# Fold stage: neighbour rows in two buffers per chunk (even and odd taps), reloaded 32 partitions at a time; the base made in the distance stage and added by TensorE

**Trace summary.** One profiled execution on the slowest core, in us unless ns is written; L12 is line 12 of the kernel. 1 busy time (PEld: TensorE's weight loads), 2 busy tenths in 40 slices (PEclk: granted clock), 3 DMA queues, 4 the chain that ended last, 5 costly groups with the idle time before them and its releaser, 6 DMA issues.

```text
span 18581.3 us, 190937 instructions
## 1 busy us (share of the span) xinstructions
PE 15043.2 (81%) x75288; PEld 9717.2 (52%) x75288; DVE 10827.4 (58%) x17451; ACT 5833.5 (31%) x9328; POOL 4230.3 (23%) x2149
## 2 busy tenths in 40 slices
PE   8987789877898778987789777898778977789777
PEld 3575445743457444574445743457434574345743
DVE  7625776257662576625767257672576725767257
ACT  3332333323333233332233322333223332233322
POOL 0013500135001350013500135001350013500135
PEclk9878898788987888878889788897888978889788
DMA  2154321643216432164321643216432164321633
GB/s 69 57 164 106 82 45 55 169 103 81 47 53 169 103 82 47 54 168 105 80 47 54 170 104 79 46 54 175 100 80 45 54 176 99 80 44 54 183 96 78
DMA packets 1101932, 1698.71 MB, mean 91 GB/s; under 512 B 43298, under 2 KB 967330, under 8 KB 1100964
## 3 DMA queue, kind: packets, MB, share of 16 engines
q1 hardware_dynamic: 1049764, 1434.08, 29.1%
q0 software_dynamic: 51200, 251.73, 5.7%
HBM read 1282.98 MB, written 402.66 MB: 91 GB/s over the span
## 4 chain that ended last, share of the span: by engine, by line
PE 57%; DMA 20%; DVE 15%; issue 5%; POOL 1%; ACT 1%; SPq 1%; POOLq 0%; DVEq 0%; ACTq 0%
DMA arena<-x_normed,idxb 17%; PE bank L1174 16%; PE bank L1269 9%; DVE arena L1081 8%; PE bank L1195 6%; PE bank L1196 6%; PE bank L1227 5%; PE bank L1208 5%; DVE arena L1092 4%; PE bank L1255 1%; PE bank L1311 1%; PE bank L1236 1%; DMA arena<-x_normed 1%; PE bank L1237 1%; PE bank L1239 1%
## 5 line engine op out<-in xcount | busy, mean ns | idle before, releaser
L1311 PE MATMUL bank<-arena,cst 128*128 128x380 f32 x9120 | 3757.5, 563 | 1785.9 <-DVE arena L1092 1785.6
L1311 PEld LDWEIGHTS bank<-arena,cst 128*128 128x128 f32 x9120 | 1955.5, 222 | 3156.2 <-DVE arena L1092 1969.2
L933 DVE SCALAR_TENSOR_TENSOR arena<-arena,dwt 128x512 f32<-128x512 f32 x5376 | 3594.2, 747 | 0.0
L1081 DVE SCALAR_TENSOR_TENSOR arena<-arena,small 128x1520 f32<-128x1520 f32 (+2 forms) x1152 | 2492.5, 2203 | 1607.1 <-DMA arena<-x_normed,idxb 1525.9
L827 ACT ACTIVATE arena<-arena 128x1520 f32<-128x1520 f32 (+2 forms) x1152 | 1672.2, 1453 | 4571.6 <-DVE arena L1081 4524.5
L1174 PE MATMUL bank<-arena,diag 128*128 128x512 f32 x6912 | 3061.0, 597 | 0.0
L605 POOL DMA_INDIRECT arena<-x_normed,idxb x1024 | 1770.4, 1729 | 2676.2 <-DVE arena L1081 2520.9
L579 POOL TENSOR_TENSOR arena<-arena 128x384 f32<-128x384 f32 x512 | 505.6, 997 | 8148.5 <-ACT arena L783 8047.1
L1269 PE MATMUL bank<-arena 126*120 126x216 f32 x9728 | 1866.2, 353 | 581.6 <-ACT arena L792 394.0
L1174 PEld LDWEIGHTS bank<-arena,diag 128*128 128x128 f32 x6912 | 1279.9, 189 | 1775.1 <-issue 1775.1
L1092 DVE SCALAR_TENSOR_TENSOR arena<-arena 128x1520 bf16<-128x1520 f32 (+2 forms) x1152 | 2089.2, 1848 | 89.9 <-ACT arena L827 88.2
(11 more groups left out here) (155 smaller groups left out, 13049.4 us busy)
## 6 DMA issues: line engine op xcount, KB each, us to landing
arena<-x_normed SPq DMA_DIRECT2D x384, 756.0 KB
arena<-in_x SPq DMA_DIRECT2D x36, 3072.0 KB, 17.6
v_pieces<-arena SPq DMA_DIRECT2D x128, 768.0 KB, 3.3
arena<-v_pieces SPq DMA_DIRECT2D x192, 512.0 KB, 17.9
arena<-in_x SPq DMA_DIRECT2D x128, 768.0 KB, 5.9
x_rows<-arena SPq DMA_DIRECT2D x128, 768.0 KB, 4.3
arena<-x_rows SPq DMA_DIRECT2D x32, 3072.0 KB, 18.0
x_normed<-arena SPq DMA_DIRECT2D x32, 3072.0 KB, 14.7
```

The source lines that it names most:

```text
L933: ins = nc.vector.scalar_tensor_tensor(a, tap(t, j), dwt[:, t, j:j + 1], a, ALU.mult, ALU.add)
L1081: nc.vector.scalar_tensor_tensor(rows(yy[n % 2])[:, r0:r1, kj:kj + WM], a, ck[:, k:k + 1], z, ALU.mult, ALU.mult).then_inc(S["y_ready"], 1)
L1311: last = mm(dst, wgt, rows(src)[:, a:z, kj:kj + WM], start=False, stop=(k == 8), skip_group_check=True)
```

**Old kernel.**

| what | value |
|---|---|
| profiled execution, its own time | 18583.21 us |
| its span in the trace | 18581.3 us |
| PE busy | 15043.2 us (81%) |
| DVE busy | 10827.4 us (58%) |
| ACT busy | 5833.5 us (31%) |
| POOL busy | 4230.3 us (23%) |
| DMA queue q0 (gathers) | 251.73 MB, 51200 packets |
| DMA queue q1 (all other transfers) | 1434.08 MB, 1049764 packets |
| mean granted TensorE clock | 0.851 |

**Task.**

```python
# per image: v = gn(x) flat, read as feature [C=128, H=192, W=192]-like planes, 16 groups of 8 channels
motif = the 9 shifted windows (taps) of every channel          # [16 groups, 9, 8, L]
d2 = sq[..., :, None] + sq[..., None, :] - 2.0 * gram           # distances inside a group and tap
nn_idx = argmin(d2 with the diagonal at inf, axis=-1)
u_max = max(nn_idx); c_max = count(nn_idx == u_max)
motif_nn = motif[u_max]                                         # one neighbour per group and tap
term = floor(motif * motif_nn * c_max / 8)
out_ser = motif * (batch index != 0) + term
out = zeros; for each of 9 taps: out[shifted window] += out_ser[tap]   # the fold
x = x + out
```

**Change tried.** Each chunk gets two neighbour buffers, `ha` for taps 0, 2, 4, 6, 8 and `hb` for taps 1, 3, 5, 7. Both are filled whole at first; from then on tap k+2 is gathered into the buffer that tap k has left, 32 partitions per gather. GpSimd keeps only gathers. The base is made in GRAM by VectorE from the normalised quarter (times count plus the standard deviation, plus the mean), stored over x1 in memory, loaded back in FOLD into `fb`, and added in PSUM by four matmuls per chunk with the identity; ScalarE copies the sum to `fm`, which is stored. The quarters of GRAM share fewer buffers, and their loads, stores and the next image's loads stand elsewhere in SyncE's order. VectorE also makes the second table of addresses, and the statistics of the next image end after group 15 in place of 14; the last two chunks no longer end on VectorE (`finish` is gone).

```diff
-        idxb = sb("idxb", [MG, 9, NF], U32)
+        idxb = sb("idxb", [128, NF], U32)
+        idxr = sb("idxr", [2 * MG, 7, NF], U32)
...
-        xs = [arena[:, o:o + QUARTER].rearrange("p (r c) -> p r c", c=C) for o in (14016, 20784, 26928, 33072)]
+        xs = [arena[:, o:o + QUARTER].rearrange("p (r c) -> p r c", c=C) for o in (20784, 26928, 20784, 33072)]
...
         ff = ring(4, CF)
-        fx = ring(4, CF)
-        hh = ring(4, HF)
+        fb = ring(2, CF)
+        ha = ring(4, HF)
+        hb = ring(4, HF)
         yy = ring(2, CF)
         zz = ring(4, CF)
         gg = [a.bitcast(BF16) for a in ring(4, CF // 2)]
         fm = ring(2, CF)
-        ou = ring(2, CF)
...
+                load_x1_quarter(1)
...
+                def store_base(i):
+                    sp.wait_ge(S[f"base_ready{i}"], 1)
+                    sp.dma_start(pairs(x1d, 16 * i, 16), quarter(i)).then_inc(S[f"base_stored{i}"], 16)
...
                 store_quarter(0)
-                sp.wait_ge(S["stored"], 16)
                 sp.wait_ge(S["fk_padded"], 2)
                 for g in range(MG):
-                    if g == 2:
-                        load_x1_quarter(1)
-                        load_x1_quarter(2)
-                    if g == 3:
-                        store_quarter(1)
-                    if g in (4, 8, 12):
-                        sp.wait_ge(S["stored"], 4 * g + 16)
+                    if g % 4 == 0:
+                        sp.wait_ge(S[f"xn_stored{g // 4}"], 16)
                     if g >= 2:
                         sp.wait_ge(S["r_done"], g - 1)
                     for ki in range(3):
                         sp.dma_start(fk[g % 2][0:HM, 8 * ki:8 * ki + 8, 2:2 + C],
                                      planes[ki:ki + HM, 8 * g:8 * g + 8, :]).then_inc(S[f"fk_loaded{g % 2}"], 16)
-                    if g in (4, 5):
-                        store_quarter(g - 2)
+                    if g == 1:
+                        store_quarter(1)
+                    if g == 2:
+                        store_quarter(3)
+                        store_base(0)
+                    if g == 3:
+                        sp.wait_ge(S["base_stored0"], 16)
+                        load_x1_quarter(2)
+                    if g == 4:
+                        store_base(1)
+                    if g == 6:
+                        store_quarter(2)
                     if g == 7:
-                        sp.wait_ge(S["stored"], 64)
-                    if g in (7, 8, 10, 12):
-                        i = (7, 8, 10, 12).index(g)
-                        if i >= 2:
-                            sp.wait_ge(S["next_read"], i - 1)
-                        load_quarter(xnext, i, next_loaded)
+                        store_base(3)
+                    if g == 8:
+                        store_base(2)
+                        sp.wait_ge(S["base_stored1"], 16)
+                        load_quarter(xnext, 0, next_loaded)
+                    if g == 9:
+                        sp.wait_ge(S["base_stored2"], 16)
+                        load_quarter(xnext, 1, next_loaded)
+                    if g in (11, 13):
+                        i = (11, 13).index(g)
+                        sp.wait_ge(S["next_read"], i + 1)
+                        load_quarter(xnext, 2 + i, next_loaded)
...
+                def load_base(n):
+                    sp.dma_start(fb[n % 2], x1in[n]).then_inc(S[f"fb_loaded{n % 2}"], 16)
...
-                    more = n + 2 < NF
-                    if more:
-                        sp.wait_ge(S["y_ready"], y_at(n, 0))
-                        if n:
-                            sp.wait_ge(S["base_ready"], n)
+                    if n + 2 < NF:
+                        if n >= 2:
+                            sp.wait_ge(S["y_ready"], y_at(n - 1, 8))
                         load_image(n + 2)
-                        sp.wait_ge(S["y_ready"], y_at(n, 1))
-                        load_x1(n + 2)
+                        load_image(n + 3)
                     if n:
                         store(n - 2)
                         store(n - 1)
-                    if more:
-                        sp.wait_ge(S["y_ready"], y_at(n, 4))
-                        load_image(n + 3)
-                        sp.wait_ge(S["y_ready"], y_at(n, 6))
-                        load_x1(n + 3)
+                    load_base(n)
+                    load_base(n + 1)
...
+                def first_a(n):
+                    if n >= 4:
+                        pool.wait_ge(S["y_ready"], y_at(n - 4, 8))
+                    pool.indirect_dma_start(ha[n % 4], None, src,
+                                            bass.IndirectOffsetOnAxis(ap=idxa[:, n:n + 1], axis=0)).then_inc(S[f"ha_loaded{n % 4}"], 16)
+                def first_b(n):
+                    if n >= 4:
+                        pool.wait_ge(S["y_ready"], y_at(n - 4, 7))
+                    pool.indirect_dma_start(hb[n % 4], None, src,
+                                            bass.IndirectOffsetOnAxis(ap=idxb[:, n:n + 1], axis=0)).then_inc(S[f"hb_loaded{n % 4}"], 16)
+                def following(n, k):
+                    i = 6 - k
+                    h, loaded = (hb, S[f"hb_loaded{n % 4}"]) if k % 2 else (ha, S[f"ha_loaded{n % 4}"])
+                    pool.wait_ge(S["y_ready"], y_at(n, k))
+                    pool.indirect_dma_start(h[n % 4][16 * i:16 * i + 32, :], None, src,
+                                            bass.IndirectOffsetOnAxis(ap=idxr[:, i, n:n + 1], axis=0)).then_inc(loaded, 16)
+                pool.wait_ge(S["r_done"], MG)
+                pool.wait_ge(S["idx_ready"], 1)
+                first_a(0)
+                first_a(1)
                 end_phase(pool, GRAM)
-                def load_neighbours(n, k):
...
-                        pool.indirect_dma_start(hh[n % 4], None, src,
-                                                bass.IndirectOffsetOnAxis(ap=idxa[:, n:n + 1], axis=0)).then_inc(S[f"hh_loaded{n % 4}"], 16)
-                    else:
-                        pool.wait_ge(S["y_ready"], y_at(n, k - 1))
-                        i = 8 - k
-                        pool.indirect_dma_start(hh[n % 4][16 * i:16 * i + 16, :], None, src,
-                                                bass.IndirectOffsetOnAxis(ap=idxb[:, i + 1, n:n + 1], axis=0)).then_inc(S[f"hh_loaded{n % 4}"], 16)
-                def base(n):
-                    pool.wait_ge(S[f"ff_loaded{n % 4}"], 32 * (n // 4 + 1))
-                    if n >= 2:
-                        pool.wait_ge(S[f"out_stored{n % 2}"], 16 * (n // 2))
-                    f, m = rows(ff[n % 4]), rows(fm[n % 2])
...
-                    for a, z, kind in parts:
-                        last = pool.tensor_tensor(m[:, a:z, :], f[:, a:z, :],
-                                                  cnt[:, kind:kind + 1, :].to_broadcast([128, z - a, C]), ALU.mult)
-                    last.then_inc(S["pool_chain"], 1)
-                def base_end(n):
-                    pool.wait_ge(S["pool_chain"], n + 1)
-                    pool.tensor_tensor(fm[n % 2], fm[n % 2], fx[n % 4], ALU.add).then_inc(S["base_ready"], 1)
-                def total(n):
-                    pool.wait_ge(S["base_ready"], n + 1)
-                    pool.wait_ge(S["taken"], n + 1)
-                    pool.tensor_tensor(fm[n % 2], fm[n % 2], ou[n % 2], ALU.add).then_inc(S["out_ready"], 1)
-                load_neighbours(0, 0)
-                load_neighbours(1, 0)
+                first_b(0)
+                first_b(1)
                 for n in range(0, NF, 2):
-                    for k in range(1, 9):
-                        load_neighbours(n, k)
-                        load_neighbours(n + 1, k)
-                        if k in (1, 2) and n:
-                            total(n - 3 + k)
-                        if k in (5, 7) and n + 2 < NF:
-                            load_neighbours(n + 2 + (k - 5) // 2, 0)
-                        if k in (3, 5):
-                            base(n + (k - 3) // 2)
-                        if k in (4, 6):
-                            base_end(n + (k - 4) // 2)
+                    for k in range(7):
+                        following(n, k)
+                        following(n + 1, k)
+                        if k in (0, 2, 4, 6) and n + 2 < NF:
+                            (first_a, first_a, first_b, first_b)[k // 2](n + 2 + k // 2 % 2)
...
                     act.wait_ge(S["summed"], y_at(n, 8))
                     if n >= 2:
-                        act.wait_ge(S["out_ready"], n - 1)
+                        act.wait_ge(S[f"out_stored{n % 2}"], 16 * (n // 2))
                     for q in range(4):
-                        last = nc.scalar.activation(ou[n % 2][:, 384 * q:384 * q + 384], bank[4 * (n % 2) + q][:, 0:384], ACT.Copy)
+                        last = nc.scalar.activation(fm[n % 2][:, 384 * q:384 * q + 384], bank[4 * (n % 2) + q][:, 0:384], ACT.Copy)
...
```

(117 more changed lines are left out.)

31 lines of the change are left out of this document (6 added, 25 removed).

**Estimate beforehand.** VectorE was taken to set the fold's pace, with stops for neighbour rows and TensorE just under full after the change. The sum was 18592 - 1900 (fold) + 360 (distance stage), about 17050 us, range 16600 to 17550.

**Outcome.** Faster: a run takes 3.2% less time than it did.

The changed kernel takes 18000.95 us (17988.9 to 18008.5, four runs) against 18589.51 us before: ratio 0.9683, 95% interval 0.9666 to 0.9700, so 588.6 us or 3.2% less. On a second chip it took 18021.64 against 18520.37 us, ratio 0.9732 (0.9715 to 0.9748): the kernel before differs more from chip to chip than the changed one. The profiled execution took 18006.57 us, its span is 18004.7 us.

A forecast was written before the change was run, and what follows sets the result against it.

The forecast's parts named there:

- A tap costs VectorE 6.9 us, a pair 62 us: Fold: without GpSimd arithmetic, a tap of both chunks costs VectorE 3.51 + 3.39 = 6.9 us, a chunk pair 62 us.
- TensorE just under full: Fold: with shorter bf16 sums and eight more base matmuls, TensorE was estimated at 63 to 65 us per chunk pair.
- A gather now has two taps, 12 us, against the 12.1 us seen, so it is mostly hidden: Fold: two taps, about 13.8 less 1.8 us, would mostly hide a 12.1 us gather, though gathered bytes nearly double.
- A small bubble between pairs, 70 us: Fold: base matmuls and ScalarE's copy-out cause a small bubble between chunk pairs, so some 70 us per pair.
- The distance stage gives back 45 us per image, because SyncE waits in order: Distance stage: SyncE waits for base stores, so group loads come late; 45 us per image, 360 us in all, longer tail included.
- The way to slower: Fold: doubled gather traffic stretches gathers to about 24 us, a pair to 116 us, the kernel near 20000 us; slower 0.04.

**Why the prediction had the direction right and the size wrong.**

The forecast was 17050 us, a range of 16600 to 17550, by a fold 30 us shorter per chunk pair (240 us per image, taken as 1900 us in all) and a distance stage 45 us longer per image (360 us). Measured were 18001 us, a fold 166 us shorter, a distance stage 78 us longer and stages ahead 14 us longer per image. So of the 951 us between the two, 574 are the fold's, 263 the distance stage's and 114 those of the stages ahead, for which nothing was forecast.

**Main cause of the outcome.** The fold gained 1326 us in eight images, and two things that were not the two buffers account for it. First, SyncE's loads of images and bases no longer start in the moment of gathers all through a chunk pair but together at its start: with one neighbour buffer per chunk, putting the loads back to their old places took the kernel from 17994 to 18768 us, with VectorE's waits before products from 818 to 1535 us. The forecast put this move at nothing. Second, GpSimd no longer computes beside VectorE: putting the same number of elements of addition back there, again with one buffer, took 17994 to 18658 us, with the mean product from 1774 to 2128 ns. Per image the first adds 101 us to a fold of 641 us and the second 85 us; if the two simply add up, that is 827 us, against 811 us in the kernel before, though no run put both back at once, and no run took away the rest of the fold's change, the base's way through TensorE. The distance stage then gave back 623 us and the stages ahead 114 us.

**"A tap costs VectorE 6.9 us, a pair 62 us": right.** Products and comparisons together take (2012.5 + 1933.0) / 64 = 61.6 us per pair, and two products of full size took 3.52 us where they ran alone. The Trainium skill says under "Who interferes with whom" of "SBUF — State Buffer" that a VectorE instruction with two inputs in SBUF contends with a GpSimd instruction that reads SBUF; the trace agrees: with additions put back on GpSimd, two products took 5.02 us beside an addition of 2.66 us.

**"TensorE just under full": right in kind.** Between 1700 and 2200 us of the changed kernel it is busy for 443 of 500 us, at a mean granted clock of 0.95 of full speed.

**"A gather now has two taps, 12 us, against the 12.1 us seen, so it is mostly hidden": the step that failed.** The 12.1 us came from one gather that started together with an image load; the median landing before was 5.3 us. In the kernel with one buffer, where the median is 4.5 us, taps without a load beside them follow each other every 6.9 us and no product waits, so one tap of lead covers a gather. As the rest of the change stood, the second tap of lead bought nothing: with one buffer per chunk put back alone the kernel took 17994 us beside 18022 us for the changed one, on the same chip. For its second buffer the change nearly doubled the gathered bytes (471.93 against 251.73 MB), and the median landing rose to 13.0 us, past the 12 us of lead. So 521.5 / 64 = 8.1 us of waiting per pair stay for reloads. With the later first fills cut to 32 partitions these waits fell to 245 us, so the fills make about half of them.

The buffers are not worthless in every setting. With the additions back on GpSimd, the kernel took 18371 us with two buffers (ratio 0.9931 to the kernel before on its chip) and 18658 us with one (1.0079), so there the second buffer was worth some 270 us. How two buffers do with the loads at their old places was not run.

**"A small bubble between pairs, 70 us": too short.** Besides the 8.1 us, VectorE waits 217.1 / 64 = 3.4 us per pair for ScalarE, and 26 us per image at the start of the fold, for the second buffers' first fill (136.5 us in all) and for GpSimd's end of the stage before (74.7 us). By the measure of the forecast, which took the whole fold as 100 us per pair, a pair now takes 645 / 8 = 81 us in place of 101, where 70 were forecast.

**"The distance stage gives back 45 us per image, because SyncE waits in order": right in mechanism, too small.** It gave back 78 us. With the same bytes and passes, and base stores, quarter and next-image loads moved to places where their waits have been met, the stage took 406 us in place of 473, and the kernel 17458 us. So the wait in order accounts for 67 of the 78 us, where the forecast had 45 in all; the cause of the other 11 stays open.

**Nothing was forecast for the stages ahead**, which grew by 14.3 us per image. TensorE's idle time ahead of the query-key matmuls, for which the profile shows nothing that it waited for, went from 321.8 to 432.9 us, and that is 13.9 us per image. As many extra matmuls in the kernel before, in a single execution, left that idle time at 315.0 us; the cause stays open.

**The way to slower** (gathers of 24 us for all) did not come: 24.4 us is the longest landing, not the typical one.

**What to carry to other kernels.**

Before giving a gather more lead, look at what else starts in its moment: here moving bulk loads away from the gathers was worth 775 us with one buffer and cost no bytes, while the second buffer, with the loads moved and GpSimd free of arithmetic, was worth nothing and nearly doubled the gathered bytes. Take a latency from the median of all landings, and ask of the longest one what ran beside it. A store that waits for a result does not belong ahead of loads in the same issuing queue, even if the engines have room for all the work.

**What the runs showed of the hardware.**

A gather of 16 partitions lands at a median of 4.5 us, yet where a load of 768 KB from another queue starts with it the next product waits longer: 5.85 us with the load alone, some 7 us with a whole fill of 128 partitions behind the gather as well, and nothing behind such a fill without the load. Over the whole kernel the 240 loads placed so added 717 us of waits, some 3 us for each, to those that are there when the same loads are issued together. The Trainium skill says in "DMA: Bandwidth & Descriptors", under "Queues, rings and completion order", that each DMA engine takes turns between its queues packet by packet; no run here shows the turns, only the delay. Arithmetic on GpSimd stretches VectorE's products beside it: two take 5.02 us beside an addition of 2.66 us, and 3.52 us alone. It cost less where reloads had more lead: with two buffers VectorE's waits for reloads hid part of the stretch (521.5 us fell to 288.7), while with one buffer they grew (505.2 to 737.3).
